# Two-layer conditioned transformer block: the product with V moved ahead of the fourth pair of a step's scores

### Which function is being tuned?

```python
# layer 0
h = modulate(layernorm(x), shift_msa, scale_msa)
qkv = (h @ qkv_w.T + qkv_b).reshape(b, n, 3, 16, 16)
attn = where(mask, q @ k.T * 0.25, -1e9)
x = x + gate_msa * ((softmax(attn) @ v) @ proj_w.T + proj_b)
h = modulate(layernorm(x), shift_mlp, scale_mlp)
x = x + gate_mlp * (gelu(h @ fc1_w.T + fc1_b) @ fc2_w.T + fc2_b)
# layer 1
h = gamma * layernorm(x) + beta
att = softmax(q @ k.T) / 16            # no mask
h1 = (att @ v) @ Wp.T + bp + x
out = (gamma * layernorm(h1) + beta) + h1
```

### What was edited?

In every step but the first, `pv` (and `evac`, ScalarE's copy of `acc` at the end of an item) moves from behind the fourth pair and the dense work to between the third pair (`st` 2 and 3) and the fourth (`smax` 2 and 3). The order of the fills, and with it the bank of each, stays as it was. VectorE's own order stays too; on ScalarE only `evac` moves, ahead of the step's extra work.

```diff
@@ -170,7 +170,7 @@
                 st = [("st", u, i, s, k) for k in range(4)]
                 sm = [maxima(step, k) for k in range(4)]
-                plan += [st[0], st[1], *sm[0], *sm[1], st[2], st[3], *sm[2], *sm[3], *extra]
+                plan += [st[0], st[1], *sm[0], *sm[1], st[2], st[3]]
                 if u + i + s > 0:
 
                     n = u * STEPS + i * KT + s - 1
@@ -178,6 +178,7 @@
                     plan.append(("pv", pu, pi, ps))
                     if ps == KT - 1:
                         plan.append(("evac", pu, pi))
+                plan += [*sm[2], *sm[3], *extra]
```

### What did one profiled run look like?

How to read it: one execution, slowest core, us unless ns; L and a number is a source line. 1 busy time by engine, 2 the same in 40 slices (tenths; PEclk the granted TensorE clock), 3 DMA queues, 4 the chain that set the end, 5 groups by cost and what they waited for, 6 DMA issues and landing times.

```text
span 1038.3 us, 16236 instructions
## 1 busy us (share of the span) xinstructions
PE 989.5 (95%) x5424; PEld 472.0 (45%) x5424; DVE 800.1 (77%) x1515; ACT 663.1 (64%) x1326; POOL 231.2 (22%) x324
## 2 busy tenths in 40 slices
PE   5898999999999999999999999999999999999995
PEld 3643443334455555554344545555533443434332
DVE  4678899999788666677688976676668889999925
ACT  1133777877558567666666585676567566677783
POOL 5683600000005122113500241122143001100002
PEclk9897999999999999999999999999999999999999
DMA  8635550034200300002713003000028030300001
GB/s 288 155 142 123 133 125 2 2 63 64 52 13 2 62 2 2 1 1 82 179 28 63 2 7 57 1 2 1 1 106 181 1 63 21 68 17 2 2 2 40
DMA packets 27293, 56.03 MB, mean 54 GB/s; under 512 B 5595, under 2 KB 12765, under 8 KB 25545
## 3 DMA queue, kind: packets, MB, share of 16 engines
q1 hardware_dynamic: 26504, 53.29, 21.4%
q10 hardware_dynamic: 708, 1.72, 0.5%
HBM read 35.57 MB, written 18.90 MB: 52 GB/s over the span
## 4 chain that ended last, share of the span: by engine, by line
PE 64%; DVE 11%; issue 7%; POOL 6%; ACT 5%; SPq 4%; DMA 3%; POOLq 0%; ACTq 0%; DVEq 0%
PE acc L603 16%; PE bank L569 15%; PE bank L588 9%; DVE mx L886 7%; PE bank L641 6%; PE bank L651 6%; PE bank L549 4%; PE bank L557 3%; ACT prob L717 2%; SPq L475 2%; POOL gi L1110 2%; PE bank L629 1%; PE bank L612 1%; DMA ks<-k_parts 1%; ACT ge L746 1%
## 5 line engine op out<-in xcount | busy, mean ns | idle before, releaser
L886 DVE TENSOR_REDUCE mx<-bank 128x1 f32<-128x512 f32 x1024 | 634.8, 683 | 123.5 <-PE bank L569 114.5
L717 ACT ACTIVATE prob<-bank 128x512 f32<-128x512 f32 x1024 | 528.5, 608 | 169.1 <-PE bank L588 169.0
L569 PE MATMUL bank<-ks,qs 49*128 49x512 f32 x1024 | 317.9, 437 | 13.1 <-DMA ks<-k_parts 5.3
L603 PE MATMUL acc<-prob,va 128*17 128x512 f32 x2048 | 277.1, 601 | 2.4 <-ACT prob L717 2.4
L588 PE MATMUL bank<-qs,ks 51*128 51x512 f32 x1024 | 238.1, 452 | 2.8 <-DMA qs<-mrow 2.2
L588 PEld LDWEIGHTS bank<-qs,ks 51*128 51x128 f32 x1024 | 104.2, 186 | 237.3 <-ACT prob L717 77.4
L569 PEld LDWEIGHTS bank<-ks,qs 49*128 49x128 f32 x1024 | 139.3, 188 | 134.7 <-ACT prob L717 71.7
L1088 POOL TENSOR_SCALAR mpart<-negm 128x16 fp32r<-128x16 f32 x32 | 6.8, 212 | 385.5 <-DVE negm L893 385.5
L603 PEld LDWEIGHTS acc<-prob,va 128*17 128x17 f32 x2048 | 39.6, 95 | 63.9 <-ACT prob L717 34.1
L549 PE MATMUL bank<-hT,wqkv 128*128 128x512 f32 x128 | 62.6, 630 | 3.2 <-ACT hT L686 3.2
L641 PE MATMUL bank<-hT,wfc 128*128 128x256 f32 x256 | 63.8, 393 | 0.0
(11 more groups left out here) (87 smaller groups left out, 622.1 us busy)
## 6 DMA issues: line engine op xcount, KB each, us to landing
q_parts<-parts SPq DMA_DIRECT2D x16, 512.0 KB, 2.8
k_parts<-parts SPq DMA_DIRECT2D x16, 512.0 KB, 2.7
qs<-q_parts SPq DMA_DIRECT2D x64, 128.0 KB
ks<-k_parts SPq DMA_DIRECT2D x32, 256.0 KB
qs<-q_parts SPq DMA_DIRECT2D x64, 64.0 KB
ks<-k_parts SPq DMA_DIRECT2D x32, 128.0 KB
xs<-in_x SPq DMA_DIRECT2D x4, 512.0 KB, 10.8
qs<-mrow SPq DMA_DIRECT2D x128, 4.0 KB
```

The costliest lines, as they stand in the source:

```text
L569: pe.matmul(wait_bank(pe, e)[:, :], qs[s][rows_, i % 2, h, qt * P:(qt + 1) * P], ks[s][rows_, h, kh * 512:(kh + 1) * 512], start=True, sto ...
L603: mm = pe.matmul(acc[h * CW:h * CW + VW, :], va[:, s, (i // 2) * HG + h, :], prob[:, (n - 1) % 2, h, :], start=(s == 0), stop=(s == KT - 1 ...
L717: act.activation(prob[:, step % 2, h, :], bank_of(e)[:, :], ACT.Exp).then_inc(exp_done, 1)
L886: dve.tensor_reduce(mx[:, item(u, i) % 2, h * TQ + qt, kh:kh + 1], bank_of(e)[:, :], AX.X, ALU.max).then_inc(mx_out, 1)
```

### How long did it take before?

| | before |
|---|---|
| median of 3 runs | 1042.05 us |
| the profiled execution, its own time | 1040.14 us |
| its span in the profile | 1038.3 us |
| TensorE matmuls busy | 989.5 us (95%) |
| VectorE busy | 800.1 us (77%) |
| ScalarE busy | 663.1 us (64%) |
| GpSimd busy | 231.2 us (22%) |
| mean granted TensorE clock | 0.985 |

### What was expected?

The prediction took TensorE to bound the steps, its matmuls covering 98% to 99% of the middle stretches. A net 0.21 us over 256 steps gave 54 us, a fifth off about 44 us: 998 us, range 970 to 1028.

### Faster or slower?

Change in run time: +1.1%.

The changed kernel takes 1052.71 us (median of 4 runs, 1048.38 to 1054.58) against 1040.62 us (median of 4 runs before, 1038.43 to 1042.25): the ratio is 1.0107, with a 95% interval of 1.0079 to 1.0134. The profiled execution spans 1051.3 us at a mean granted TensorE clock of 0.979; TensorE is busy 994.9 us (95%), VectorE 806.5 us (77%), ScalarE 664.6 us (63%).

The account below looks back on a forecast made before the run.

Parts of the forecast that it names:

- The wait that was to go: Last matmul of a step's fourth pair idles 0.41 us for the first score's exponential; 0.47 us in each step would go.
- a change of work: Where dense work follows, the fourth pair stands between two other kinds of work; a pair behind such a change takes 0.50 us.
- The bound on steps without dense work: In steps without dense work, VectorE's 2.48 us for four maxima allows only about half of the 0.47 us gain.
- The price of a lone fourth pair: Before dense work, third and fourth pair cost about 0.40 and 0.50 us where 0.24 and 0.87 stood; net gain 0.21 us.
- The other side: VectorE keeps the last two maxima's banks, the next third pair waits as long as the fourth did; 1065 us.
- The added price: Added change of work of 0.26 us in some 180 steps, 47 us, less half of it hidden.

### Why was the prediction wrong: the freed wait came back at another bank?

The prediction put the time at 998 us (970 to 1028), 4% faster; it came out 1.1% slower, 1052.7 us. A step's third pair below is its transposed scores 2 and 3, its fourth pair the scores 2 and 3 whose maxima VectorE takes; V stands for the product with V; each score needs a PSUM bank that an earlier reader has left.

**The wait that was to go did go, but it was smaller than counted.** The prediction read that the last score of a step's fourth pair waits 0.41 us for the bank of the same step's first exponential, and took 0.47 us in each of the 256 steps for it, 120 us. With V ahead of that pair all but 7 of its 200 waits (71.7 us of weight-load idle time) disappeared, and the scores for the maxima cover 67.6 us less (250.3 instead of 317.9).

**The step that failed: nothing was set against it but a change of work.** The prediction took the third pair's length, 0.40 us, over unchanged. But the change delays the fourth pair by V's 1 us, so its maxima end that much later, and the next step's third pair takes the bank of the first of them. The weight load of that pair's second score waited 115 times (47.4 us) for a maximum, 0.51 us in a typical step without dense work; all transposed scores together waited 187 times (67.4 us). The transposed scores cover 53.8 us more (291.9 instead of 238.1), so most of what was freed came back there. The main cause of the missing gain is this loop: fourth pair, maximum, third pair of the next step, V, fourth pair. It is 2.69 us long in a step without dense work (projections, the MLP and other such products), where the old loop through the exponential was 2.59 us. Two cuts show it. With the maxima taken over half the columns, a step without dense work fell to 2.42 us in the new order and stayed at 2.59 us in the old one, and the new order was 2.3% faster than the old one instead of 1.1% slower. With the exponentials over half the columns it was the other way round: 2.38 us in the old order, 2.69 us in the new.

**The bound on steps without dense work was the wrong one.** The prediction let them fall until VectorE's 2.48 us for four maxima binds, and counted half of 0.47 us as gain. What binds is not VectorE's throughput but one maximum's latency inside a loop with V: 2.69 us. VectorE can do better: in the old order with halved exponentials it took four whole maxima in each step of 2.38 us. The 108 steps without dense work on TensorE that ran at the full clock in both traces became 6.0 us longer in all. Where a step ends with one more fill of a bank (the maxima's own small transposes), the next step's third pair waits for the fourth pair's second maximum, one maximum later. Such a step and the next took 3.17 + 2.85 = 6.02 us, 0.64 us more than two plain steps, and with halved maxima 2.86 + 2.33 = 5.19 us, 0.35 us more: each time about the distance of two maxima, 0.60 and 0.34 us.

**The price of a lone fourth pair was too high, not too low.** The prediction netted 0.21 us for a step with dense work, with 0.40 and 0.50 us for a third and a fourth pair that each stand next to another kind of work. In a step with a projection and no wait they took 0.33 and 0.43 us up to the start of that work, and the step gained 0.35 us (3.72 to 3.37). The Trainium skill, page "TensorEngine Tiling (Array Packing)", section "Key Properties", says that changing the tiling mode drains TensorE. The trace agrees in kind (the pairs use TensorE's rows in two halves, the other products all 128): a pair ahead of other work takes 0.33 to 0.43 us to the start of that work, a pair between two pairs 0.23 us. The 67 steps with projections, V or transposes gave 13.5 us, the only group that got shorter; that is 0.20 us a step and not 0.35, as the third pair had to wait in some of these steps too.

**The MLP was not priced.** In the old order V stood between fc1, the MLP's first product, and the next step's scores. Now ScalarE's four reads of fc1's bank meet these scores: the weight load of a third pair waited for them 16 times, 13.0 us, and the 32 steps with fc1 grew by 6.5 us (4.82 to 5.02 us each). That loss stayed when the maxima were halved (6.3 us); when the reads of fc1 were halved, these steps came to 4.81 us and the waits to 6.2 us. How much the old order would have gained from the same cut was not tried.

**The other side was named and left outside the range.** The prediction's own counter-case was that VectorE keeps the last two maxima's banks, the next third pair waits as long as the fourth did, and 0.26 us for the added change of work in some 180 steps, half of it hidden, comes on top: 1065 us. The wait is what happened. The added price is not: steps with projections got shorter, and the loss came from the longer loop and from fc1. So that 1065 us lies near 1052.7 is in part luck. The sign could have been worked out from the trace of the kernel before: 0.53 us to the start of a reader, 0.68 us for a maximum, 0.43 us to V and 0.98 us of V make an estimate of 2.6 us before any signalling, no less than the old step.

**A part of the loss is the clock.** In the profiled executions 6.1 of the 11.1 us by which the steps grew stand in four steps in which TensorE waited 3.43 us for keys (1.36 us before) and then ran at a granted clock of 0.50 for 10.2 us. Without the nine steps that touch a stretch at 0.50 in one of the two traces the growth is 5.0 us. The prediction did not speak of the clock, and no run shows whether the new order brings this fall; it does not change why the gain failed to come.

The Trainium skill, page "PSUM — Partial Sum Buffer", section "PSUM bank collisions raise a hardware error", has software guard each bank with semaphores between engines; section "Specifications (TRN2)" gives eight banks. This kernel does so, with seven banks for eight scores, and the trace shows what such a guard costs when the ring (the banks in their order of use) is shorter than the step: some score must wait for a reader of its own step or of the one before. The Trainium skill's page "Perfetto Trace Analysis", section "Optimization Strategy", reads a gap that keeps repeating as a possible lack of buffers. Here the gap, 0.36 us on average in each of the fourth pair's 200 waits, was inside what the page of the profile counts as TensorE busy, and the weight loads' idle time showed it.

### What carries over to other kernels?

Before a product is moved to fill a wait, follow the ring of buffers one turn further: list for each fill which reader frees its buffer, and when that reader runs in the new order. Then add up the loop that the new wait closes, with the latency of one reader and of the work that now lies inside the loop, and compare it with the old loop, not with the busy time of the reader's engine. Long independent work belongs outside the loop, behind the last score whose reader is slow, where it runs while that reader works.

### What did the runs show of the hardware?

- Latency and throughput of a maximum differ: one over 512 columns of a bank frees it 0.75 us after it starts, four back to back take 2.48 us, and in a longer row one starts every 0.60 us. Over 256 columns the first figure is 0.48 us and four take 1.42 us.
- In the new order, halving the columns took the maxima from 646.5 to 378.8 us of VectorE's time and 3.9% off the kernel (1052.71 to 1011.55 us). The same cut took 0.6% off the old order: what an engine's shorter work is worth depends on whether a loop runs through it, here with VectorE 77% busy in both orders.
- The weight load of the pair's second score waits while the first score of that pair streams, so a bank wait of 0.5 us shows as one pair of 0.96 us and not as idle time of TensorE.
- At a granted clock of 0.50 (1.2 of 2.4 GHz) the eight matmuls of a product with V took 1.91 us in the kernel after (at 525.35 us), at 1.00 they took 1.05 us. The clock fell 1.3 us after TensorE had idled for 3.43 us, waiting for a DMA.
